# Centring the residual once per step, with b2 in the freed channel

## The chip, the core and the metric

The kernel runs on one core of a Trainium2 chip. What is measured is the device time of one execution in microseconds. Five engines work from queues of their own and meet only at semaphores: TensorE (matrix products, PE in the profile; its weight loads are PEld), VectorE (DVE), ScalarE (ACT), GpSimd (POOL) and SyncE (SP, which issues the DMAs).

## What is computed

A block of a transformer on 2 x 1024 tokens of 128 channels: a windowed attention (16 heads of 8 channels, window of 32 tokens), then eight experts of which each token takes its top two. Both parts have an adaptive layer norm ahead and a gate behind. Cut to what matters here, for the tokens `xt` that enter the experts:

```python
scores = xt @ gate_w
ew, ei = jax.lax.top_k(scores, K)                    # K = 2
ew = jax.nn.softmax(ew, axis=-1)
wE = jnp.sum(ew[None, :, :] * mask, axis=-1)         # weight of each expert, per token
h = gelu(jnp.einsum('td,edf->etf', xt, w1) + b1[:, None, :])
o = jnp.einsum('etf,efd->etd', h, w2) + b2[:, None, :]
y = _layernorm(xt[None, :, :] + o, ln_g[:, None, :], ln_b[:, None, :])   # over the 128 channels
out = jnp.einsum('et,etd->td', wE, y)
```

All eight experts are computed for every token. The layer norm takes the mean out of `xt + o`, expert by expert. The mean is linear: it can be taken out of `xt`, of `w2` and of `b2` apart, before they are summed.

## The kernel before

The tokens are worked in eight steps of 256 (two tiles of 128). `body(i)` of each engine holds the attention of step i, the projections up of step i, the front of step n = i + 1 (norm, q, k, v, scores) and the projections down of step f = i - 1. The order on each engine is written out by hand in its `body`; there is no scheduler. PSUM has eight banks: four for scores (`S`), two for everything that is turned or projected (`U`), two for the experts' sums (`zB`).

TensorE (`body`, L1106): `down(f, 0)` and the start of `down(f, 1)`, then the turns of the exponentials (`turn`, L991) with the rest of `down(f, 1)`, `turn_weights` (L1051, waits for `wexp`), `values` (L1002), the projections of step n (L922, L928, L938) with `down(f, 2)`, `out_proj` (L1067, waits for `attnT`), `down(f, 3)`, `scores` (L982) with `turn_x2` (L1078) between their halves, `gate` (L1088) and eight projections up (`up`, L876 to L878: three products each for two chunks of an expert).

`down(f, q)` makes quarter q of step f: four experts (q // 2) for one tile (q % 2), in one bank of 512 columns. `down_start` (L1026) opens the bank with three products of 512 columns: the token's high part times `center` (the identity less 1/128, repeated for four experts), its low part times `center`, and a matrix of ones times `b2_rows`, whose first two rows hold the centred b2 in a high and a low part. So the residual is centred anew in each quarter, for four experts at once. Then come the experts' own products (L1020). High and low parts are there because the operands are of type fp32r; the two parts together carry an fp32 value.

VectorE (`body`, L816) follows with h2T (L729) and its high and low part after `turn_x2`, `scale` of quarter 2, `take_gate`, `top_two`, `scale` of quarter 3 (L665), the statistics of the next step but one, four shifts (L603 and L606: row maximum, then subtract, for one bank of scores each), and at the start of the next `body` the weights (L619 to L631, which end with `wexp` and wait for `gexp`), then `zsum`, `scale` of quarter 0, q_st (L595, after the query projection), `scale` of quarter 1, the attention's normalisation and the transpose `attnT` (L708).

ScalarE runs the gelus (L489), a table load, exp 0 (L450), `gexp` (L467) and exp 1 to 3. GpSimd makes the reciprocal roots (L293, L315) and sums the experts. At the start it clears buffers with memsets, `b2_rows` among them (L281), and ScalarE casts two operands, `ones_r` and `center_r` (L499, L500), ahead of `w1_hi` (L502).

## Time and profile before

| | us |
|---|---|
| three runs, median | 245.47 (245.43 to 246.61) |
| the profiled execution, its time | 245.09 |
| its span in the profile | 243.3 |
| TensorE busy | 226.8 (93%) |
| VectorE busy | 179.3 (74%) |
| ScalarE busy | 155.5 (64%) |
| GpSimd busy | 136.1 (56%) |

The profile is of one execution. A product's end on TensorE is modelled and overlaps with the start of the next, so the pace of products is read from start to start and not from their lengths. "Idle before" in brackets is the time for which the engine stood, with the instruction that ended the wait. The chain of waits follows the last instruction back to whatever released it, step by step.

### The profile page before, as it was taken

Reading aid. Unit: us, or ns where it says so; the run is one execution under the profiler, and the core shown is the slowest. Engines: PE = TensorE matmul, PEld = TensorE weight load, DVE = VectorE, ACT = ScalarE, POOL = GpSimd, SP = SyncE. Lnnn points to the kernel's source line nnn. Section 1 sums busy time; section 2 is a strip of 40 time slices with the busy share of each in tenths; the row PEclk is TensorE's granted clock in tenths of the full one; section 3 lists DMA queues with packets and bytes.
Section 4 is the critical chain, followed back from the end, with each engine's and each line's share of the span. In section 5 each row is a group of like instructions: output and inputs, shape, how many; then the busy total and the mean of one; then the engine's idle time right before and its main releaser. Section 6 shows DMA issues by size and latency. Waiting matters only on the chain.

```text
span 243.3 us, 7802 instructions
## 1 busy us (share of the span) xinstructions
PE 226.8 (93%) x3069; PEld 198.3 (81%) x3069; DVE 179.3 (74%) x570; ACT 155.5 (64%) x419; POOL 136.1 (56%) x254
## 2 busy tenths in 40 slices
PE   7878899999999999999999999999999999889950
PEld 3555599889988899889988999889988998679950
DVE  2898778776988499777978598759968694663275
ACT  2358439844993869664984599385975498337830
POOL 8166755366814772467625771577336752476175
PEclk9999999999999999999999999999999999999995
DMA  6950000000000000000000000000000000000000
GB/s 188 355 231 3 1 3 3 1 3 4 12 14 3 3 0 22 7 0 4 22 3 3 3 1 24 5 0 3 22 5 0 3 23 4 3 0 6 19 0 23
DMA packets 5652, 6.23 MB, mean 26 GB/s; under 512 B 336, under 2 KB 5104, under 8 KB 5360
## 3 DMA queue, kind: packets, MB, share of 16 engines
q1 hardware_dynamic: 5616, 5.74, 7.4%
q8 instruction: 24, 0.39, 0.7%
q14 instruction: 12, 0.10, 0.1%
HBM read 4.68 MB, written 1.05 MB: 24 GB/s over the span
## 4 chain that ended last, share of the span: by engine, by line
PE 72%; DVE 19%; POOL 5%; issue 2%; ACT 1%; POOLq 0%; ACTq 0%; DVEq 0%
PE z L1020 16%; PE score L991 6%; PE score L982 5%; DVE q_st L595 5%; PE turns L876 5%; PE turns L877 5%; PE turns L878 5%; DVE ypart L665 3%; PE score L1002 3%; PE score L1067 2%; PE z L1042 2%; PE z L1043 2%; PE z L1044 2%; PE turns L922 2%; PE turns L1088 2%
## 5 line engine op out<-in xcount | busy, mean ns | idle before, releaser
L1020 PE MATMUL z<-w,hid 128*128 128x128 f32 x480 | 61.6, 276 | 0.0
L1020 PEld LDWEIGHTS z<-w,hid 128*128 128x128 f32 x480 | 58.8, 191 | 3.1 <-issue 1.0
L489 ACT ACTIVATE hid<-turns,pack_ffn 128x256 f32<-128x256 f32 x96 | 38.6, 518 | 27.2 <-PE turns L878 27.2
L328 POOL TENSOR_TENSOR ypart<-ypart 128x256 f32<-128x256 f32 (+1 forms) x60 | 36.1, 601 | 16.0 <-DVE ypart L665 13.0
L314 POOL TENSOR_SCALAR zvar<-zss 128x4 f32<-128x4 f32 x32 | 8.2, 256 | 60.2 <-DVE zss L651 52.2
L665 DVE SCALAR_TENSOR_TENSOR ypart<-z,zcoef,ln_gG 128x128 f32<-128x128 f32 x120 | 34.1, 340 | 1.8 <-POOL zcoef L319 1.7
L315 POOL TENSOR_TENSOR zrstd<-zvar,mhalf 128x4 f32<-128x4 f32 x32 | 32.2, 1008 | 2.7
L876 PE MATMUL turns<-h_hi,w_hi 128*128 128x256 f32 x96 | 27.8, 290 | 0.2 <-DVE h_lo L733 0.2
L878 PE MATMUL turns<-h_hi,w_lo 128*128 128x256 f32 x96 | 27.0, 281 | 0.0
L877 PE MATMUL turns<-h_lo,w_hi 128*128 128x256 f32 x96 | 27.0, 281 | 0.0
L442 ACT ACTIVATE v_bd<-turns 64x512 f32<-64x512 f32 x16 | 10.1, 632 | 20.6 <-PE turns L938 20.5
L606 DVE TENSOR_TENSOR sdif<-score,smax 128x512 f32<-128x512 f32 x32 | 22.1, 691 | 1.1
L450 ACT ACTIVATE prob<-sdif 128x512 f32<-128x512 f32 x32 | 20.1, 628 | 3.0 <-DVE sdif L606 2.8
L475 ACT ACTIVATE zsq<-z 128x128 f32<-128x128 f32 x64 | 16.8, 278 | 8.1 <-PE z L1020 8.0
L456 ACT ACTIVATE probT<-score 128x512 f32<-128x512 f32 x32 | 19.1, 596 | 4.2 <-PE score L991 3.3
L603 DVE TENSOR_REDUCE smax<-score 128x8 f32<-128x512 f32 x32 | 21.6, 675 | 0.0
L991 PE MATMUL score<-pack_proj,prob 128*128 128x128 f32 x128 | 20.6, 283 | 0.9 <-ACT prob L450 0.9
L876 PEld LDWEIGHTS turns<-h_hi,w_hi 128*128 128x128 f32 x96 | 18.1, 188 | 0.3 <-DVE h_lo L733 0.3
L877 PEld LDWEIGHTS turns<-h_lo,w_hi 128*128 128x128 f32 x96 | 18.1, 189 | 0.0
L878 PEld LDWEIGHTS turns<-h_hi,w_lo 128*128 128x128 f32 x96 | 18.1, 189 | 0.0
L991 PEld LDWEIGHTS score<-pack_proj,prob 128*128 128x128 f32 x128 | 13.9, 141 | 4.4 <-ACT prob L450 3.8
L982 PEld LDWEIGHTS score<-kT,q_st 32*128 32x128 f32 x512 | 16.3, 186 | 1.3 <-issue 1.2
(157 smaller groups left out, 506.0 us busy)
## 6 DMA issues: line engine op xcount, KB each, us to landing
w<-in_w SPq DMA_DIRECT2D x2, 1024.0 KB, 6.8
out_x<-yout SPq DMA_DIRECT2D x8, 128.0 KB, 1.8
x_tokens<-in_x SPq DMA_DIRECT2D x1, 896.0 KB, 6.6
ln_g<-in_ln_g SPq DMA_DIRECT2D x1, 512.0 KB
pack_mod<-in_pack_mod SPq DMA_DIRECT2D x1, 385.0 KB, 3.1
pack_proj<-in_pack_proj SPq DMA_DIRECT2D x1, 193.0 KB, 4.2
pack_att<-in_pack_att SPq DMA_DIRECT2D x1, 130.5 KB, 4.1
x_tokens<-in_x SPq DMA_DIRECT2D x1, 128.0 KB, 3.0
```

What stands on the lines that cost most here:

```text
L315: cf.link(g.tensor_tensor(zrstd[:, b, :], zvar[:, b, :], mhalf[:, 0:HALF], ALU.pow))
L328: cf.link(g.tensor_tensor(ypart[:, tt, at:at + n, :], ypart[:, tt, at:at + n, :], ypart[:, tt, at + n:at + 2 * n, :], ALU.add))
L489: last = a.activation(hid[:, e, c, :], up_bank(i, e)[:, c * STEP:(c + 1) * STEP], ACT.Gelu, bias=b1[:, e, c:c + 1])
L603: ca.link(v.reduce_max(smax[:, s % 2, :], sc, axis=AX))
L606: v.tensor_tensor(by_key(sdif[:, s, :]), sc, bc(smax[:, s % 2, :], 2, KEYS), ALU.subtract).then_inc(shifted, 1)
L665: last = v.scalar_tensor_tensor(ypart[:, tt, ee, :], z_bank(f, q)[:, e * D:(e + 1) * D], zcoef[:, q % 2, e:e + 1], ln_gG[:, b, ee, :], ALU ...
L876: mm(outp, a_hi, b_hi, start=True, stop=False)
L877: mm(outp, a_hi, b_lo, start=False, stop=False)
L878: return mm(outp, a_lo, b_hi, start=False, stop=True)
L982: last = mm(S[g][:, blk * KEYS:(blk + 1) * KEYS], q_st[rows[g], blk, :, :].rearrange("p h q -> p (h q)"), kT[rows[g], b, key:key + KEYS], ...
L991: last = tr(S[s][:, m * P:(m + 1) * P], prob[:, s, m * P:(m + 1) * P], ident[:, :])
L1020: last = mm(z_bank(f, q)[:, e * D:(e + 1) * D], hid[:, ee, c, tt * P:(tt + 1) * P], w2[:, ee * CH + c, :], start=False, stop=e == HALF - 1 ...
```

## The change

The residual is centred once per step instead of once per quarter. A new product `centre(i)` on TensorE, in fp32 and 256 columns wide, stands behind the fourth expert's projection up and writes the 127 first channels of the centred tokens into bank z1 (S[1] in the last step); channel 127 stays zero. Two new instructions on VectorE (`split_centred`, between shift 0 and shift 1) take it out of the bank in a high and a low part, `hc_hi` and `hc_lo`; in row 127 they set ones in both. `down_start` has two products instead of three: each part times `spread_r`, whose 127 first rows are the identity with -1 in the last column (the centred channels sum to zero, so the last is minus the sum of the others) and whose last row carries b2, its high part for `hc_hi` and its low part for `hc_lo`. Quarter 0 waits for `hc_s`. The first expert's products of quarter 1 move ahead of turn 0. At the start two memsets of `ones`, the memset of `b2_rows` and the two casts go; a cast of 128x2048 into `spread_r` takes their place, the DMAs of b2 wait for it, and the pack that holds `center` is 130 columns wider.

```diff
-            g.memset(ones[:, :], 0.0).then_inc(ones_s, 1)
-            pool.wait_ge(ones_s, 1)
-            g.memset(ones[0:2, :], 1.0)
...
-            g.memset(b2_rows[:, :, :].bitcast(fp32), 0.0)
...
-                a.activation(ones_r[:, :], ones[:, :], ACT.Copy)
-                a.activation(center_r[:, :], center[:, :], ACT.Copy)
+                a.activation(spread_r[:, :, :, :].rearrange("p a e d -> p (a e) d"), bc(spread[:, :], 1, 2 * EXPERTS),
+                             ACT.Copy).then_inc(spread_s, 1)
...
+            def split_centred(i):
+
+                dve.wait_ge(hc_done, i + 1)
+                if i > 0:
+                    dve.wait_ge(z_done, 4 * i)
+                v.tensor_scalar(hc_hi[:, :], hc_bank(i)[:, 0:STEP], units[:, 0:1], None, ALU.add).then_inc(hc_hi_s, 1)
+                dve.wait_ge(hc_hi_s, i + 1)
+                v.scalar_tensor_tensor(hc_lo[:, :], hc_bank(i)[:, 0:STEP], units[:, 1:2], hc_hi[:, :].bitcast(fp32),
+                                       ALU.add, ALU.subtract).then_inc(hc_s, 1)
...
                 if nxt:
-                    for s in range(GROUPS):
-                        shift(n, s)
+                    shift(n, 0)
+                if att:
+                    split_centred(i)
+                if nxt:
+                    shift(n, 1)
+                    shift(n, 2)
+                    shift(n, 3)
...
-                mm(by_e, h2_hi[:, f % 2, tok], bc(center_r[:, :], 1, HALF), start=True, stop=False, skip_group_check=True)
-                mm(by_e, h2_lo[:, f % 2, tok], bc(center_r[:, :], 1, HALF), start=False, stop=False, skip_group_check=True)
-                mm(by_e, ones_r[:, :], b2_rows[:, half * HALF:(half + 1) * HALF, :], start=False, stop=False,
-                   skip_group_check=True)
+                experts = slice(half * HALF, (half + 1) * HALF)
+                if q == 0:
+                    pe.wait_ge(hc_s, f + 1)
+                mm(by_e, hc_hi[:, tok], spread_r[:, 0, experts, :], start=True, stop=False, skip_group_check=True)
+                mm(by_e, hc_lo[:, tok], spread_r[:, 1, experts, :], start=False, stop=False, skip_group_check=True)
...
+            def centre(i):
+
+                if i == STEPS - 1:
+                    pe.wait_ge(x1_s, i + 1)
+                elif i > 0:
+                    pe.wait_ge(u_done, 4 * i)
+                mm(hc_bank(i)[:, 0:STEP], center[:, :], h2T[:, :], start=True, stop=True).then_inc(hc_done, 1)
...
                     down_start(f, 1)
+                    products(f, 1, 0, 1)
...
                     up(i, 3)
+                    centre(i)
                     up(i, 4)
...
-        "center": (np.eye(D) - 1.0 / D).astype(f4),
+        "center": ((np.eye(D) - 1.0 / D) * (np.arange(D) < D - 1)[None, :]).astype(f4),
+        "spread": ((np.eye(D) - (np.arange(D) == D - 1)[None, :]) * (np.arange(D) < D - 1)[:, None]).astype(f4),
+        "units": (np.arange(D) == D - 1)[:, None].astype(f4) * np.array([[1.0, 2.0]], f4),
```

What stands on the engines' queues, in three places. In these rows a line number, an operation, what it writes and reads, the size of what it writes, and in brackets the semaphores that it waits for; the line numbers are those of each kernel.

TensorE in the projections up of a middle step, at the end of the fourth expert and the start of the fifth, before (`turns1` and `turns0` are the banks of these two experts):

```order
L876 MATMUL turns1<-h2_hi,w1_hi 128x256
L877 MATMUL turns1<-h2_lo,w1_hi 128x256
L878 MATMUL turns1<-h2_hi,w1_lo 128x256
L876 MATMUL turns0<-h2_hi,w1_hi 128x256 [waits gelu_s]
L877 MATMUL turns0<-h2_lo,w1_hi 128x256
```

The same place on TensorE in the changed kernel:

```order
L891 MATMUL turns1<-h2_hi,w1_hi 128x256
L892 MATMUL turns1<-h2_lo,w1_hi 128x256
L893 MATMUL turns1<-h2_hi,w1_lo 128x256
L1107 MATMUL z1<-h2T,pack_ffn 128x256 [waits u_done]
L891 MATMUL turns0<-h2_hi,w1_hi 128x256 [waits gelu_s]
L892 MATMUL turns0<-h2_lo,w1_hi 128x256
```

The centre product stands between them, reads h2T, writes z1 and waits for `u_done`, that is for VectorE's scale of all four quarters of the step before.

TensorE at the start of a `body`, from the first opening product of quarter 0 to `turn_weights`, before (L1020 are the experts' products, L991 the turns):

```order
L1042 MATMUL z<-center_r,h_hi 128x512
L1043 MATMUL z<-center_r,h_lo 128x512
L1044 MATMUL z<-b_rows,ones_r 128x512
L1020 MATMUL z<-w,hid 128x128 x8
L1042 MATMUL z<-center_r,h_hi 128x512
L1043 MATMUL z<-center_r,h_lo 128x512
L1044 MATMUL z<-b_rows,ones_r 128x512
L991 MATMUL score<-pack_proj,prob 128x128 x4
L1020 MATMUL z<-w,hid 128x128 x4
L991 MATMUL score<-pack_proj,prob 128x128 x4
L1051 MATMUL turns<-pack_proj,wexp 8x128 x2
```

The same place on TensorE in the changed kernel (L1039 are the experts' products, L1006 the turns):

```order
L1064 MATMUL z<-spread_r,hc_hi 128x512
L1065 MATMUL z<-spread_r,hc_lo 128x512
L1039 MATMUL z<-w,hid 128x128 x8
L1064 MATMUL z<-spread_r,hc_hi 128x512
L1065 MATMUL z<-spread_r,hc_lo 128x512
L1039 MATMUL z<-w,hid 128x128 x2
L1006 MATMUL score<-pack_proj,prob 128x128 x4
L1039 MATMUL z<-w,hid 128x128 x2
L1006 MATMUL score<-pack_proj,prob 128x128 x4
L1071 MATMUL turns<-pack_proj,wexp 8x128 x2
```

One opening product of each quarter is gone, and two of the experts' products of quarter 1 have moved from behind turn 0 to before it; `turn_weights` (L1051, now L1071) keeps its place behind turn 1.

VectorE in a middle step, the four shifts and the first instruction of the weights, before:

```order
L603 TENSOR_REDUCE smax<-score 128x8 [waits scored]
L606 TENSOR_TENSOR sdif<-score,smax 128x512 [waits exped,v_att]
L603 TENSOR_REDUCE smax<-score 128x8 [waits scored]
L606 TENSOR_TENSOR sdif<-score,smax 128x512 [waits exped,v_att]
L603 TENSOR_REDUCE smax<-score 128x8 [waits scored]
L606 TENSOR_TENSOR sdif<-score,smax 128x512 [waits exped,v_att]
L603 TENSOR_REDUCE smax<-score 128x8 [waits scored]
L606 TENSOR_TENSOR sdif<-score,smax 128x512 [waits exped,v_att]
L619 TENSOR_SCALAR gden<-gexp 128x2 [waits gexp_s]
```

The same place on VectorE in the changed kernel:

```order
L603 TENSOR_REDUCE smax<-score 128x8 [waits scored]
L606 TENSOR_TENSOR sdif<-score,smax 128x512 [waits exped,v_att]
L689 TENSOR_SCALAR hc_hi<-z,pack_ffn 128x256 [waits z_done,hc_done]
L691 SCALAR_TENSOR_TENSOR hc_lo<-z,pack_ffn,hc_hi 128x256 [waits hc_hi_s]
L603 TENSOR_REDUCE smax<-score 128x8 [waits scored]
L606 TENSOR_TENSOR sdif<-score,smax 128x512 [waits exped,v_att]
L603 TENSOR_REDUCE smax<-score 128x8 [waits scored]
L606 TENSOR_TENSOR sdif<-score,smax 128x512 [waits exped,v_att]
L603 TENSOR_REDUCE smax<-score 128x8 [waits scored]
L606 TENSOR_TENSOR sdif<-score,smax 128x512 [waits exped,v_att]
L619 TENSOR_SCALAR gden<-gexp 128x2 [waits gexp_s]
```

The two new instructions stand behind the first shift; three shifts and all of the weights are queued behind them.

## Rows read from the trace of the kernel before

**Rows 1.** Busy time of each engine in one middle step, out_proj to out_proj.

```profile
133.31:159.83 26.52, 26.37 (x374) 23.93 (x374) 20.95 (x68) 18.73 (x51) 15.10 (x30) 1.00 0.03 8
```

**Rows 2.** Chain that ended last: start us, length us, engine, tile, line.

```profile
133.31 0.71 PE score L1067 x4
...
155.64 1.90 DVE q_st L595 x4
...
159.33 0.46 DVE attnT L708
...
186.36 0.71 PE score L1067 x4
```

**Rows 3.** TensorE in order of time, middle step and seventh weights: start, us, line.

```profile
134.09 0.39 PE L1043 MATMUL z<-center_r,h_lo 128*128 128x512 f32 x1
134.32 0.40 PE L1044 MATMUL z<-b_rows,ones_r 128*128 128x512 f32 x1
...
137.60 0.44 PE L1078 MATMUL turns<-pack_proj,xn 128*128 128x128 f32 x2
...
142.41 0.28 PE L876 MATMUL turns<-h_hi,w_hi 128*128 128x256 f32 x1
...
148.41 0.66 PE L991 MATMUL score<-pack_proj,prob 128*128 128x128 f32 x4
...
150.24 0.38 PE L1051 MATMUL turns<-pack_proj,wexp 128*8 128x128 f32 x2
...
154.47 0.70 PE L922 MATMUL turns<-hT,pack_proj 128*128 128x256 f32 x2
155.01 0.59 PE L928 MATMUL turns<-hT,pack_proj 128*128 128x256 f32 x2
...
203.29 0.38 PE L1051 MATMUL turns<-pack_proj,wexp 128*8 128x128 f32 x2
```

**Rows 4.** VectorE in order of time, the same middle step.

```profile
138.07 0.54 DVE L729 TENSOR_SCALAR h2T<-turns,modT 128x256 f32<-128x256 f32 x1 [0.98 <-PE turns L1078]
138.65 0.29 DVE L732 CAST h_hi<-h2T 128x256 fp32r<-128x256 f32 x1
...
141.35 1.11 DVE L665 SCALAR_TENSOR_TENSOR ypart<-z,zcoef,ln_gG 128x128 f32<-128x128 f32 x4
...
143.75 0.69 DVE L606 TENSOR_TENSOR sdif<-score,smax 128x512 f32<-128x512 f32 x1
...
147.72 0.69 DVE L606 TENSOR_TENSOR sdif<-score,smax 128x512 f32<-128x512 f32 x1
148.48 0.17 DVE L619 TENSOR_SCALAR gden<-gexp 128x2 f32<-128x2 f32 x1
...
149.99 0.18 DVE L631 TENSOR_TENSOR wexp<-wsel 128x16 f32<-128x16 f32 x1
```

**Rows 5.** ScalarE in order of time, the same middle step.

```profile
148.26 0.19 ACT L467 ACTIVATE gexp<-gdif 128x2 f32<-128x2 f32 x1
```

**Rows 6.** Waits over the whole span: who for whom, us, times, longest.

```profile
DVE gden L619 <- ACT gexp L467: 9.2, 3, 7.8
```

**Rows 7.** The start, in order of time: VectorE, GpSimd, ScalarE.

```profile
5.23 0.25 DVE L570 BATCH_NORM_AGGREGATE mv<-stats 128x2 f32<-128x6 f32 x2
6.82 0.34 DVE L575 TENSOR_SCALAR xn<-x_tokens,mv,rstd 128x128 f32<-128x128 f32 x1 [1.34 <-POOL rstd L293]
...
3.43 0.95 POOL L281 MEMSET b_rows<- 128x1024 f32 x1
...
5.77 0.22 POOL L292 TENSOR_SCALAR var<-mv 128x2 f32<-128x2 f32 x1
...
13.04 1.90 ACT L502 ACTIVATE w_hi<-w 128x2048 fp32r<-128x2048 f32 x1
16.85 0.63 ACT L450 ACTIVATE prob<-sdif 128x512 f32<-128x512 f32 x1 [1.92 <-DVE sdif L606]
```

**Rows 8.** The end of the last step, VectorE.

```profile
237.26 1.12 DVE L665 SCALAR_TENSOR_TENSOR ypart<-score,zcoef,ln_gG 128x128 f32<-128x128 f32 x4 [0.33 <-POOL zcoef L319]
```

## What the change should do to the time

> **What bounds the kernel now.** I read the busy time of one step first, then the chain of waits, then the three engines' own lists around the place that the change touches. In a middle step of 26.52 us TensorE is busy for 26.37, VectorE for 20.95, ScalarE for 18.73 [rows 1]. That looks like a TensorE bound, but the chain of waits says more [rows 2]: it leaves TensorE once in every step, from the query projection to the output projection, where q_st (155.64), scale of quarter 1, the attention normalisation and the transpose attnT (159.33) run on VectorE without a break until `out_proj` starts at 159.83. What TensorE does in these 4.2 us has room; what it does in the other 22 us counts. The step is the stretch from one `out_proj` (133.31) to the next (159.83), and these stand a period apart in all middle steps.
>
> Second, what else is as late as TensorE in the other 22 us. VectorE starts h2T at 138.07 and works through scale, top_two, stats and four shifts to 148.41 (147.72 + 0.69); gden starts at 148.48 and wexp ends at 150.17 (149.99 + 0.18) [rows 4]. `turn_weights` (L1051), which needs wexp, starts on TensorE at 150.24 [rows 3]. On ScalarE, gexp, which gden also needs and which follows the gelus, a table load and exp 0, ends at 148.45 (148.26 + 0.19) [rows 5]. So three engines reach `turn_weights` within 0.1 us of each other, and a delay on any of them moves everything behind it on TensorE: values, turn 2 and 3, the projections, then q_st and `out_proj`. How much room VectorE has before gexp: 0.03 to 0.1 us in a middle step. In the wait list VectorE waited long for gexp only three times in eight, 9.2 us with 7.8 of them in the last step, so the first and the seventh time it was 1.4 us together, some 0.7 each [rows 6]. The seventh one checks this: with 0.7 us of room on VectorE, from `out_proj` at 186.36 to `turn_weights` at 203.29 are 16.93 us, as from 133.31 to 150.24 [rows 2, 3]. VectorE is not late today, but only just.
>
> **The change, part by part.**
> *Removed from TensorE:* one of three 512-column products of each quarter. One takes 0.23 us, start to start (134.09 to 134.32) [rows 3]; 32 of them are 7.4 us. Four per step: the one of quarter 2 stands under the VectorE stretch of the chain and is worth nothing; that of quarter 3 stands between `out_proj` and `turn_x2` (137.60), so `turn_x2`, h2T and all of VectorE's list start 0.23 us earlier; those of quarters 0 and 1 stand between the projections up and `turn_weights`, 0.46 us.
> *Added on TensorE:* eight centre products, 128x256 in fp32. The nearest row is the key projection of the same form: 154.47 to 155.01, 0.54 us [rows 3]. Bounds: 0.46 (two passes at the 0.23 of a wider product) and 0.70 (the row's own length to its end). It also waits until scale of quarter 3 is done, which ends at 142.46 (141.35 + 1.11) while the fifth projection up starts at 142.41 [rows 3, 4]: 0.05 more. I take 0.59. Queued behind that wait are the four last projections up, and behind them the gelus, the table load, exp 0 and gexp: all these come 0.59 - 0.23 = 0.36 us later against `out_proj`. TensorE itself comes to `turn_weights` 0.1 us earlier than now (0.59 - 0.23 - 0.46).
> *Moved on TensorE:* the first expert of quarter 1 ahead of turn 0. It costs nothing: it fills the 0.46 us that the two shorter starts leave before exp 0 is there. Without that cover TensorE would wait about as long.
> *Added on VectorE:* two instructions of 128x256 out of PSUM, between shift 0 and shift 1. For hc_hi the nearest row is h2T, a tensor_scalar with per-partition scalars from PSUM: 0.54 us, 0.58 to the start of the next one, which waits for its result as hc_lo does [rows 4]. For hc_lo: four such instructions of 128 columns take 1.11 (0.28 each) and one instruction of 512 columns 0.69, so 256 columns lie at 0.28 + 0.41/3 = 0.42 [rows 4]; a little of that overlaps with the next, so 0.40. Sum 0.98; low 0.80 (hc_hi also at 0.4), high 1.1. By the Trainium skill (VectorE: DVE Perf Modes, the section on the TRN2 errata) such an instruction from PSUM costs 120 + 256 cycles at 0.96 GHz, an estimate of 0.39 us each or 0.78 together; the sum below would then be 1.0 us smaller; h2T with its 0.54 speaks against it. Their input is there when the centre product ends, 0.70 after 142.5 by that row, and shift 0 ends only at 144.44 (143.75 + 0.69) [rows 4], so they don't wait.
> What is queued behind them: shifts 1 to 3, then the weights, then `turn_weights`. Exp 1 to 3 stand behind gexp on ScalarE and need the shifts later than the weights do; wexp has no such room. Delay of wexp in a middle step: 0.98 - 0.23 (earlier start) - 0.1 (room before gexp) = 0.65, above the 0.36 of gexp, so VectorE decides. `turn_weights` has some hundredths of room, and I take **0.6 us per middle step**. Behind it TensorE has no gap up to the query projection, and the VectorE stretch after that follows it, so nothing takes it back.
> *The eight steps:* five middle steps (the weights of steps 1 to 5) at 0.6: 3.0. First weights: no quarter 3 stands before them, VectorE has 0.7 of room, gexp comes 0.54 later: 0.55. Seventh weights: VectorE has 0.7 of room, gexp decides: 0.35. Together +3.9.
> *Start:* the memset of b_rows, 0.95 us, leaves GpSimd's queue ahead of the first rstd, on which VectorE waits 1.34 us before xn; but the statistics themselves end at 5.48 (5.23 + 0.25), and var, rstd's first part, stands at 5.77 and can't start before them: about 0.2 us are won [rows 7]. The cast on ScalarE is now as wide as that of w_hi, 1.90 us, in place of two small ones; it is hidden by the 1.92 us that ScalarE waits before the first exp [rows 7], and without that cover it would cost up to 1.9 once. The low part of w1 on GpSimd comes as much later; its first use is behind the whole attention of step 0.
> *End:* in the last step TensorE wins 4 x 0.23 and pays 0.59, 0.3 us; but VectorE before the last scale waits only 0.33 us for its coefficients [rows 8], and what is won past that is lost there, so I take 0.2 us.
> Sum: 3.9 - 0.2 - 0.2 = **+3.5 us**. The profiled execution took 245.09 us (span 243.3 and 1.8 around it), so 248.6; the median of the three runs is 245.47, 0.38 above it, which gives 249.0. I give **248.8**. With the low ends (0.80 and 0.46) a middle step pays 0.4, and the total is 247.4; with the high ends it pays 0.8, and 250.0.
>
> **Rivals.**
> *TensorE is the bound, and VectorE's two instructions are hidden* (the other side). For it: 26.37 of 26.52 us busy. Then 32 x 0.23 - 8 x 0.59 = 2.6 us go, fewer if quarter 2's quarter of them is worth nothing: 0.8. With the start, 242.3 to 244.2; I take 243.5. It decides if the pair on VectorE takes less than 0.33 us together (0.23 regained and 0.1 of room) and the centre less than its own price; against it stand wexp and `turn_weights` 0.07 us apart. The Trainium skill (Perfetto Trace Analysis, Identifying the Most-Contended Engine) says to improve the engine of highest occupancy first, though it calls the matmul's busy share a poor measure; by that rule this change helps. The rows on which it falls are wexp and `turn_weights` [rows 3, 4].
> *It moves nothing that can be measured.* If the pair takes 0.5 us or so and the centre 0.46, gexp alone delays each step, by 0.2: some +1.2 us less 0.4, 245.9 to 246.3. For it: no row has just this form of instruction. Against: h2T is near, and it is 0.54 alone.
> *It costs more.* The centre waits for scale of quarter 3, which VectorE does late, while TensorE stands; every tenth there goes to the gelus one to one and decides once gexp is over 0.65 late, that is from 0.3 us of wait on. With 0.5 us of such wait a step pays 0.85 and the total is 250.5 or more. Against it: scale ends 0.05 us after TensorE's arrival, and both come 0.23 earlier.
>
> **How the numbers follow.** Forecast (247.4 to 250.0) 0.70, costs more 0.10, no change 0.12, faster 0.08. The range 246.6 to 250.8 leaves out the faster case and the top of the dearer one. 0.5% is 1.2 us, about what a measurement of this kernel can tell from no change: faster 0.08, same 0.12, slower 0.80.
>
> **What would show it.** In the profile of the changed kernel: `turn_weights` begins right after wexp (within 0.1 us) and some 17.5 us after `out_proj` instead of 16.93, with TensorE idle before it by over half a microsecond; gden starts right after the last sdif and not after gexp; the pair hc_hi and hc_lo takes 0.9 to 1.0 us from shift 0 to shift 1; the period of a middle step is 27.1 us. Wrong would be the forecast if the period is 26.5 or less, if hc_lo's end lies on nothing's way, or if TensorE's idle time stands before the centre product instead of before `turn_weights`.

## The result, and the profile after

| | before | after |
|---|---|---|
| median of six runs, us | 246.06 (245.43 to 247.11) | 249.04 (248.38 to 249.94) |
| profiled execution, us | 245.09 | 248.38 |
| its span | 243.3 | 246.5 |

The changed kernel takes 1.0118 times as long, with a 95% interval of 1.0094 to 1.0143: it is slower, by 1.2%. The prediction had 248.8 and a range of 246.6 to 250.8. The sum came out, but some of its terms did not, and two groups of misses cancel. Single executions of one kernel scatter by over a microsecond, and those of the kernel before lie in two groups 1.2 us apart (245.43 to 245.51 and 246.61 to 247.11), so tenths of a microsecond are read inside the traces and not from medians. Since the eight `out_proj` can be found in either trace, the 3.2 us between the spans can be divided: 0.18 lie before the first `out_proj` (26.33 against 26.15), 0.36 between the first and the second, 2.22 in the five middle steps, 0.33 in the seventh, 0.11 behind the last.

One middle step of the changed kernel, `out_proj` to `out_proj` (us, then TensorE, its weight loads, VectorE, ScalarE, GpSimd with the number of instructions, the granted clock, DMA), answers to [rows 1]: TensorE has lost 0.22 us of work, VectorE has gained 0.79, and the step is 0.45 longer.

```profile
135.19:162.16 26.97, 26.15 (x373) 23.69 (x373) 21.74 (x70) 18.96 (x51) 15.01 (x30) 1.00 0.03 8
```

The chain that ended last, in the same step (start, length, engine, tile, line), answers to [rows 2]:

```profile
146.01 0.49 DVE hc_hi L689
...
150.28 0.69 DVE sdif L606
...
152.39 0.19 DVE wexp L631
...
152.62 0.38 PE turns L1071 x2
```

In a middle step of the kernel before, the chain left TensorE only for q_st to attnT; over the whole span VectorE had 19% of it, TensorE 72%. Now it also runs on VectorE from h2T on through scale, statistics, the first shift, hc_hi, hc_lo and the three other shifts to wexp, and comes back to TensorE at `turn_weights` (L1071); q_st to attnT follow as before. Over the whole span VectorE has 42%, TensorE 37%. That is the new wait.

TensorE in the same step answers to [rows 3]. The centre product is L1107; the next projection's second product stands at 144.83, and in the old order it would have stood at 144.17 (0.12 behind the one that would have started at 144.05). The bracket is the idle time and what ended it.

```profile
139.25 0.44 PE L1098 MATMUL turns<-pack_proj,xn 128*128 128x128 f32 x2
...
144.18 0.70 PE L1107 MATMUL z<-h2T,pack_ffn 128*128 128x256 f32 x2
...
144.83 0.28 PE L892 MATMUL turns<-h_lo,w_hi 128*128 128x256 f32 x1
...
152.62 0.38 PE L1071 MATMUL turns<-pack_proj,wexp 128*8 128x128 f32 x2 [0.43 <-DVE wexp L631]
```

VectorE, answering to [rows 4]. From hc_hi to the next shift are 0.91 us, and gden follows the last sdif without a gap:

```profile
139.73 0.54 DVE L739 TENSOR_SCALAR h2T<-turns,modT 128x256 f32<-128x256 f32 x1 [0.75 <-PE turns L1098]
...
146.01 0.47 DVE L689 TENSOR_SCALAR hc_hi<-z,pack_ffn 128x256 fp32r<-128x256 f32 x1
146.52 0.48 DVE L691 SCALAR_TENSOR_TENSOR hc_lo<-z,pack_ffn,hc_hi 128x256 fp32r<-128x256 f32 x1
146.92 0.68 DVE L603 TENSOR_REDUCE smax<-score 128x8 f32<-128x512 f32 x1
...
150.28 0.69 DVE L606 TENSOR_TENSOR sdif<-score,smax 128x512 f32<-128x512 f32 x1
150.89 0.16 DVE L619 TENSOR_SCALAR gden<-gexp 128x2 f32<-128x2 f32 x1
```

ScalarE, answering to [rows 5]: behind the centre the sixth gelu waits, and gexp ends at 150.69, just ahead of gden's start.

```profile
145.62 0.84 ACT L489 ACTIVATE hid<-turns,pack_ffn 128x256 f32<-128x256 f32 x2 [0.46 <-PE turns L893]
...
150.50 0.19 ACT L467 ACTIVATE gexp<-gdif 128x2 f32<-128x2 f32 x1
```

The waits over the whole span (who for whom, us in total, times, longest) answer to [rows 6]. TensorE now stands before `turn_weights` in seven steps; in the kernel before it did in none. The last line is the centre's weight load, which waits for VectorE's scale.

```profile
DVE gden L619 <- ACT gexp L467: 6.9, 2, 6.5
...
PE turns L1071 <- DVE wexp L631: 2.7, 7, 0.4
...
PEld z L1107 <- DVE ypart L665: 1.0, 6, 0.2
```

The start answers to [rows 7]: ScalarE's wide cast, behind which w1's cast now stands, w1's low part on GpSimd, and the tokens of step 1 on VectorE. The last line is of the kernel before: there the tokens took 0.65 us, now 1.45.

```profile
12.52 1.91 ACT L499 ACTIVATE spread_r<-pack_ffn 128x2048 fp32r<-128x2048 f32 x1
...
16.31 4.98 POOL L351 TENSOR_TENSOR w_lo<-w,w_hi 128x512 fp32r<-128x512 f32 x4 [1.02 <-ACT w_hi L502]
...
20.61 1.45 DVE L575 TENSOR_SCALAR xn<-x_tokens,mv,rstd 128x128 f32<-128x128 f32 x2
...
20.70 0.65 DVE L575 TENSOR_SCALAR xn<-x_tokens,mv,rstd 128x128 f32<-128x128 f32 x2
```

The end answers to [rows 8]: GpSimd's first and last zvar, VectorE's last scale.

```profile
233.50 0.20 POOL L314 TENSOR_SCALAR zvar<-zss 128x4 f32<-128x4 f32 x1 [6.32 <-ACT zsq L475]
...
238.46 0.19 POOL L314 TENSOR_SCALAR zvar<-zss 128x4 f32<-128x4 f32 x1
...
240.23 1.13 DVE L665 SCALAR_TENSOR_TENSOR ypart<-score,zcoef,ln_gG 128x128 f32<-128x128 f32 x4
```

### The profile page after: what moved, and what is told of

Its sections match the earlier page's. It is cut to its first block, busy times and chain, and to the rows that moved or that the text cites. A ratio compares the mean times of both kernels' runs of the same rounds, so it can differ in the third digit from the quotient of the medians.

```text
span 246.5 us, 7796 instructions
## 1 busy us (share of the span) xinstructions
PE 224.9 (91%) x3053; PEld 196.2 (80%) x3053; DVE 186.9 (76%) x586; ACT 158.4 (64%) x418; POOL 135.3 (55%) x251
## 4 chain that ended last, share of the span: by engine, by line
DVE 42%; PE 37%; issue 8%; ACT 5%; POOL 5%; DMA 1%; POOLq 0%; DVEq 0%; ACTq 0%
DVE ypart L665 8%; PE z L1039 8%; DVE smax L603 6%; DVE q_st L595 5%; PE score L997 3%; PE score L1017 3%; PE score L1006 3%; DVE wsel L624 3%; DVE sdif L606 2%; ACT hid L489 2%; PE score L1087 2%; POOL zrstd L315 2%; PE turns L937 2%; PE turns L891 2%; PE z L898 1%
## 5 line engine op out<-in xcount | busy, mean ns | idle before, releaser
L1039 PEld LDWEIGHTS z<-w,hid 128*128 128x128 f32 x480 | 59.9, 191 | 3.7 <-issue 1.0
L1039 PE MATMUL z<-w,hid 128*128 128x128 f32 x480 | 62.7, 276 | 0.0
L489 ACT ACTIVATE hid<-turns,pack_ffn 128x256 f32<-128x256 f32 x96 | 39.1, 489 | 30.6 <-PE turns L893 30.6
L315 POOL TENSOR_TENSOR zrstd<-zvar,mhalf 128x4 f32<-128x4 f32 x32 | 32.9, 1029 | 2.7
L891 PE MATMUL turns<-h_hi,w_hi 128*128 128x256 f32 x96 | 29.3, 305 | 0.2 <-DVE h_lo L743 0.2
L1006 PE MATMUL score<-pack_proj,prob 128*128 128x128 f32 x128 | 20.2, 280 | 0.9 <-ACT prob L450 0.9
L575 DVE TENSOR_SCALAR xn<-x_tokens,mv,rstd 128x128 f32<-128x128 f32 x32 | 10.4, 364 | 9.7 <-POOL rstd L345 8.5
```

Of the source, the lines that this page charges most:

```text
L315: cf.link(g.tensor_tensor(zrstd[:, b, :], zvar[:, b, :], mhalf[:, 0:HALF], ALU.pow))
L489: last = a.activation(hid[:, e, c, :], up_bank(i, e)[:, c * STEP:(c + 1) * STEP], ACT.Gelu, bias=b1[:, e, c:c + 1])
L891: mm(outp, a_hi, b_hi, start=True, stop=False)
L1006: last = tr(S[s][:, m * P:(m + 1) * P], prob[:, s, m * P:(m + 1) * P], ident[:, :])
L1039: last = mm(z_bank(f, q)[:, e * D:(e + 1) * D], hid[:, ee, c, tt * P:(tt + 1) * P], w2[:, ee * CH + c, :], start=False, stop=e == HALF - 1 ...
```

## The experiments

The theory: `turn_weights` needs wexp, and wexp waits for the later of two lists: VectorE's (scale, shifts, and now the pair) and the one that ends with gexp (the projections up with the centre among them, gelus, table load, exp 0). In the changed kernel VectorE is later by 0.2 us. Rivals: the centre product alone is the cost; the pair alone is; TensorE's work is the bound.

All runs in one table. Period: from one `out_proj` to the next in a middle step. To the weights: from `out_proj` to `turn_weights` in that step. End: from the last `out_proj` to the end of the span. The end holds the last transfer, which alone differs by up to 0.35 us from trace to trace. Ratio: to the kernel before, run beside it; it carries 0.2 to 0.4% of uncertainty. Total: the ratio times 246.06, with the range that was expected.

| kernel | period | to the weights | end | ratio (95%) | total, us (expected) |
|---|---|---|---|---|---|
| before | 26.52 | 16.93 | 30.77 | 1 | 246.06 |
| after | 26.97 | 17.43 | 30.88 | 1.0118 (1.0094 to 1.0143) | 249.0 |
| e1_no_pair | 26.87 | 17.26 | 30.90 | 1.0090 (1.0057 to 1.0124) | 248.3 (247.8 to 248.7) |
| e2_no_centre | 26.96 | 17.43 | 30.45 | 1.0078 (1.0047 to 1.0109) | 248.0 (248.0 to 248.8) |
| e3_neither | 26.30 | 16.70 | 30.46 | 0.9971 (0.9948 to 0.9994) | 245.4 (244.3 to 245.6) |
| e4_stats_early | 26.87 | 17.26 | 30.92 | 1.0112 (1.0079 to 1.0145) | 248.8 (247.8 to 248.7) |
| e5_spread_late | 26.97 | 17.43 | 30.89 | 1.0112 (1.0075 to 1.0150) | 248.8 (248.4 to 248.9) |
| e6_cheap | 26.70 | 17.08 | 30.64 | 1.0048 (1.0025 to 1.0071) | 247.2 (246.2 to 247.1) |
| e7_late | 26.31 | 16.78 | 30.70 | 0.9966 (0.9947 to 0.9986) | 245.2 (245.6 to 246.5) |
| e8_best | 26.31 | 16.77 | 30.42 | 0.9942 (0.9921 to 0.9963) | 244.6 (245.1 to 246.0) |
| e9_right | 26.31 | 16.76 | 30.42 | 0.9946 (0.9925 to 0.9966) | 244.7 (244.1 to 245.2) |
| e10_right_pack | 26.30 | 16.75 | 30.40 | 0.9931 (0.9906 to 0.9956) | 244.4 (some 244.3) |
| e11_pack | 26.97 | 17.43 | 30.87 | 1.0112 (1.0080 to 1.0144) | 248.8 (248.4 to 249.0) |
| e12_before_moves | 26.53 | 16.94 | 30.82 | 0.9990 (0.9968 to 1.0012) | 245.8 (245.4 to 246.1) |

By total, e4 and e6 came out a tenth above their ranges, e7 and e8 four to five tenths below theirs.

### Pair and centre, each with and without the other

**e1_no_pair**, the pair only in step 0:

```diff
-                if att:
+                if i == 0:
                     split_centred(i)
...
-                    pe.wait_ge(hc_s, f + 1)
+                    pe.wait_ge(hc_s, 1)
```

> The changed kernel with the pair hc_hi, hc_lo made only in step 0; the openers of later steps use those old values, so the residual is left out of their result. Two limits (the theory): wexp waits for the later of VectorE's list and gexp. In the changed kernel gexp ends 0.2 us before VectorE is ready for gden, so taking 0.91 us off VectorE wins only some 0.15 to 0.2 us per middle step: period 26.8 instead of 26.97, gden right after gexp, first and seventh weights unchanged (there gexp decides already). Total 249.0 - 0.9 = 248.2, between 247.8 and 248.7. If VectorE alone is the cost (gexp hidden), the period falls by the whole 0.91 to 26.1 and the total to 244.5. If the centre's product alone is the cost, nothing changes: 249.0.

ScalarE, VectorE and TensorE before `turn_weights` (this step's `out_proj` is at 136.37):

```profile
151.67 0.19 ACT L467 ACTIVATE gexp<-gdif 128x2 f32<-128x2 f32 x1
...
150.55 0.69 DVE L606 TENSOR_TENSOR sdif<-score,smax 128x512 f32<-128x512 f32 x1
151.89 0.17 DVE L619 TENSOR_SCALAR gden<-gexp 128x2 f32<-128x2 f32 x1 [0.65 <-ACT gexp L467]
...
153.63 0.38 PE L1071 MATMUL turns<-pack_proj,wexp 128*8 128x128 f32 x2 [0.27 <-DVE wexp L631]
```

The last sdif starts at 14.18 us of the step instead of 15.09, so 0.91 us are gone from VectorE. But gden now waits 0.65 us for gexp, which is where it was, and `turn_weights` comes only 0.17 earlier. Of these the period keeps 0.10, a little less than the 0.15 to 0.2 expected. The pair is not the whole cost, as it would be if gexp were hidden.

**e2_no_centre**, the centre product only in step 0:

```diff
-                dve.wait_ge(hc_done, i + 1)
+                dve.wait_ge(hc_done, 1)
...
-                    centre(i)
+                    if i == 0:
+                        centre(i)
```

> The changed kernel with the centre's product made only in step 0; in later steps the pair is made of whatever the bank holds, so the residual is left out of their result. Two limits: VectorE still decides in the middle steps, so their period stays at 26.95, although the gelus, exp 0 and gexp come 0.55 to 0.6 us earlier; only the seventh weights, where gexp decides, gain some 0.3, and the last step up to 0.4. Total 248.5, between 248.0 and 248.8. If the centre's product is the cost, the period falls to 26.3 or 26.4 and the total to 245.3 or so. If VectorE alone is the cost: as the two limits, 248.5 to 249.

The same three places (`out_proj` at 135.22):

```profile
149.96 0.19 ACT L467 ACTIVATE gexp<-gdif 128x2 f32<-128x2 f32 x1
...
150.91 0.16 DVE L619 TENSOR_SCALAR gden<-gexp 128x2 f32<-128x2 f32 x1
...
152.64 0.38 PE L1071 MATMUL turns<-pack_proj,wexp 128*8 128x128 f32 x2 [0.76 <-DVE wexp L631]
```

Gexp comes 0.57 us earlier (14.74 of the step instead of 15.31) and nobody is served: gden follows the last sdif as before, `turn_weights` keeps its 17.43, and TensorE, with 0.6 us less to do, stands for 0.76 instead of 0.43. The centre alone is not the cost either. The seventh step, where there are no statistics and gexp decides, gained 0.49 (26.01 against 26.50), and the end 0.43; the total is a little below what was expected for that reason.

**e3_neither**, both edits together:

> The changed kernel with neither the pair nor the centre's product after step 0 (the residual is left out of the result from then on): what is left is the shorter openings alone. Two limits: both come 0.23 us earlier than in the kernel before, so a middle step takes 26.52 - 0.23 = 26.3, and the openings of quarters 0, 1 and 2 bring nothing; first weights and the start stay as in the changed kernel (+0.5 together). Total 245.0, between 244.3 and 245.6, although TensorE loses 7.4 us of work against the kernel before; far below the sum of the two single removals (0.9 + 0.5 off 249.0 would be 247.6). If TensorE's work is the bound, each of four openings counts in each step: 26.52 - 0.9 = 25.6 and 241 or less.

The same three places (`out_proj` at 133.31):

```profile
148.05 0.19 ACT L467 ACTIVATE gexp<-gdif 128x2 f32<-128x2 f32 x1
...
147.50 0.69 DVE L606 TENSOR_TENSOR sdif<-score,smax 128x512 f32<-128x512 f32 x1
148.27 0.17 DVE L619 TENSOR_SCALAR gden<-gexp 128x2 f32<-128x2 f32 x1
...
150.01 0.38 PE L1071 MATMUL turns<-pack_proj,wexp 128*8 128x128 f32 x2 [0.27 <-DVE wexp L631]
```

Period 26.30, as expected; both lists are 0.2 us ahead of the kernel before, and gden starts at 14.96 of the step, where it started at 15.17. The four kernels form a square: 16.70 to the weights with neither, 17.43 with the pair, 17.26 with the centre, 17.43 with both. With both it is the larger of the two single ones and not their sum. Taken alone from the changed kernel, the pair is worth 0.10 per step and the centre 0.01; taken together they are worth 0.67. This kernel also answers the rival that TensorE is the bound: it has four openers of 0.23 us less per step than the kernel before, 0.92 in all, and gains 0.22, what the one opener of quarter 3 is worth.

**e4_stats_early**, the pair stays, and other work leaves VectorE's list (in step 0 the statistics stay where they were):

```diff
                     add_attn(i)
+                if 0 < i < STEPS - 2:
+                    dve.wait_ge(stats2, i + 1)
+                    stats_front(n + 1)
...
                     scale(f, 3)
-                if i + 2 < STEPS:
+                if i == 0:
                     stats_front(n + 1)
```

> The whole changed kernel, with the statistics of the step after next moved on VectorE from behind scale of quarter 3 into the 1.2 us that it idles before xn2, in the five middle steps: 0.67 us leave the stretch from h2T to wexp, and the pair stays in it. Two limits: gexp takes over as in the run without the pair, 0.15 to 0.2 per middle step: period 26.8, total 248.2 (247.8 to 248.7). If VectorE alone is the cost: period 26.3, total 245.7. If the pair costs for another reason than VectorE's time (where it stands), nothing changes: 249.0.

VectorE, with the moved statistics, and gden (`out_proj` at 135.55):

```profile
137.56 0.49 DVE L567 BATCH_NORM_STATS2 stats<-x_tokens 128x6 f32<-128x128 f32 x2
...
151.07 0.17 DVE L619 TENSOR_SCALAR gden<-gexp 128x2 f32<-128x2 f32 x1 [0.39 <-ACT gexp L467]
```

To the hundredth this is e1: period 26.87, weights at 17.26, although the pair is done in full. It is VectorE's time that counts, and gexp caps what can be won with it. (Ratio 1.0112 against e1's 1.0090, with the middle steps at one pace: this shows how far the ratios can be trusted.)

### Both limits lowered

**e6_cheap**: e4, and the centre of two f32r products; the casts stand in the order of e5 below:

```diff
-                mm(hc_bank(i)[:, 0:STEP], center[:, :], h2T[:, :], start=True, stop=True).then_inc(hc_done, 1)
+                mm(hc_bank(i)[:, 0:STEP], center_r[:, :], h2_hi[:, i % 2, :], start=True, stop=False)
+                mm(hc_bank(i)[:, 0:STEP], center_r[:, :], h2_lo[:, i % 2, :], start=False, stop=True).then_inc(hc_done, 1)
```

> The whole changed kernel with both limits lowered: statistics moved as in the run before (VectorE), and the centre's product made of two f32r products of 256 columns, of h2_hi and h2_lo, in place of one in fp32 (0.24 us instead of 0.54). Two limits: VectorE needs 0.91 - 0.67 = 0.24 us more than the run with neither pair nor centre, gexp 0.3 to 0.35 more; period 26.30 + 0.3 = 26.6 (26.5 to 26.65), total 246.6 (246.2 to 247.1). The move of the statistics alone brought 0.1 per step, the removal of the whole centre 0.01, so by adding up single gains this run would have a period of 26.86 and 248.8.

```profile
150.82 0.17 DVE L621 TENSOR_SCALAR gden<-gexp 128x2 f32<-128x2 f32 x1 [0.19 <-ACT gexp L468]
```

Period 26.70: far below the 26.86 that adding up single gains gives, and 0.05 above the range. Gexp decides, and the two short products with their place among the projections cost it 0.4 us against e3 (15.12 against 14.74 of the step), where 0.3 to 0.35 were expected.

**e7_late**: nothing of the centring stands before a gelu any more. The centre goes into quarter 0's products, the pair behind shift 3, the openers behind the turns (the diff's core). In this kernel and the next each of the first products opens its columns anew, so that parts of quarters 0 and 1 don't reach the result; the work is the same.

```diff
-                    down(f, 0, 0)
-                    down(f, 0, 1)
-                    down_start(f, 1)
-                    products(f, 1, 0, 1)
+                    down_wait(f, 0)
+                    products(f, 0, 0, HALF // 2, True)
+                    centre(f)
+                    products(f, 0, HALF // 2, HALF, True)
+                    down_wait(f, 1)
+                    products(f, 1, 0, HALF // 2, True)
...
                     turn(i, 0)
...
-                    down(f, 1, 0, begun=True)
+                    opener(f, 0, False, 0, HALF).then_inc(z_done, 1)
...
                     turn(i, 1)
+                if ffn and att:
+                    opener(f, 1, False, 0, HALF // 2)
+                    opener(f, 1, True, HALF // 2, HALF)
```

> As the run before, and the centre's product goes behind the first half of quarter 0's products (into the bank of the seventh projection up), the pair behind the last shift, and the openers of quarters 0 and 1 behind the turns 0 and 1. Now nothing of the centring stands before a gelu. Two limits: gexp as in the run with neither (period 26.30), VectorE 0.24 later than that: period 26.45 to 26.55, total 246.0 (245.6 to 246.5). If TensorE's new order costs of itself (openers late), the period is above 26.6.

Period 26.31, 0.14 below the low end. I had set VectorE 0.24 behind e3 (pair less statistics) and had left out its own room: an instruction can start 0.61 us after the start of the last sdif (150.28 to 150.89 in the changed kernel), while in e3 gden started 0.77 after it, held by gexp. With these 0.16 VectorE is 0.08 late, and that is what the weights show (16.78 against 16.70); the period keeps 0.01 of it. The centre, the pair and the openers moved together in this run, and which of the three moves won how much was not tried.

**e8_best**: e7, and gidf's cast goes from VectorE to GpSimd:

```diff
-                v.tensor_copy(gidf[:, :, :], gidx[:, :, 0:2])
...
+                g.tensor_copy(gidf[:, :, :], gidx[:, :, 0:2]).then_inc(gidf_s, 1)
```

> As the run before, and the cast of the expert numbers (gidf) moves from VectorE to GpSimd: 0.17 us less between h2T and wexp on VectorE. Two limits: VectorE 0.07 above gexp: period 26.35 to 26.4, total 245.5 (245.1 to 246.0), a little faster than the kernel before. If GpSimd's cast is late for the weights, VectorE waits for it and the period is 26.5 or more.

The period stays at 26.31. Gden starts 0.09 earlier in the step (14.97 against 15.06), but TensorE's openers end no earlier, and `turn_weights` stands right behind them: again, time taken from a list that is not alone in deciding brings nothing. The shorter end in the table is the last transfer: `yout` is finished 28.2 us after the last `out_proj` in e7 and in e8.

**e9_right**: e8 with the whole computation (one product opens the bank; the openers of quarter 1 go undivided):

```diff
-                                  w2[:, ee * CH + c, :], start=opened and c == 0, stop=not opened and e == HALF - 1 and c == CH - 1,
+                                  w2[:, ee * CH + c, :], start=opened and e == 0 and c == 0, stop=not opened and e == HALF - 1 and c == CH - 1,
```

> The order of the run before with the whole computation: only the first product of quarters 0 and 1 opens its bank, and everything after it adds to it, the late openers too. The same instructions at the same places, so the same time: period 26.31 and a ratio of 0.994 to the kernel before, 244.6 where that takes 246.06 (244.1 to 245.2). Two limits: the centring then costs nothing in a middle step, and what is left is the 0.2 us that the shorter opening of quarter 3 brings. If the late openers cost more when they add to what is there, the period is above 26.4.

The end of the pair, gden, gexp, and TensorE up to `turn_weights` (L1089; `out_proj` at 134.20):

```profile
148.76 0.48 DVE L700 SCALAR_TENSOR_TENSOR hc_lo<-turns,pack_ffn,hc_hi 128x256 fp32r<-128x256 f32 x1
149.17 0.16 DVE L629 TENSOR_SCALAR gden<-gexp 128x2 f32<-128x2 f32 x1
...
148.94 0.19 ACT L476 ACTIVATE gexp<-gdif 128x2 f32<-128x2 f32 x1
...
150.72 0.40 PE L1079 MATMUL z<-spread_r,hc_lo 128*128 128x512 f32 x1
150.95 0.38 PE L1089 MATMUL turns<-pack_proj,wexp 128*8 128x128 f32 x2
```

Hc_lo, gexp (ends at 149.13) and TensorE's openers now arrive together, as the three engines did in the kernel before, and 0.2 us earlier. As a whole this kernel beats both, by 0.5% (0.3 to 0.8) the kernel before and by 1.7% the changed one (0.9946 to 1.0118, by way of the kernel before). Inside the traces, from the first `out_proj` to the end of the span, it takes 215.6 us where the kernel before takes 217.2.

**e12_before_moves**: whether the two moves would have served the old arithmetic as well. The kernel before with the edits of e4 and of e8.

> The kernel before with the two moves that lighten VectorE (statistics of the step after next into the idle time before xn2, in the middle steps; gidf on GpSimd): 0.84 us less on VectorE between h2T and wexp. Two limits: gexp is only 0.03 to 0.1 us behind VectorE there, so that it decides, and almost nothing is won: period 26.45 to 26.52, total 245.9 where the kernel before takes 246.06 (245.4 to 246.1). If VectorE were the only limit, the period would fall by up to 0.8 to 25.7 and the total by 4.

```profile
148.85 0.17 DVE L627 TENSOR_SCALAR gden<-gexp 128x2 f32<-128x2 f32 x1 [0.80 <-ACT gexp L475]
```

Gden waits 0.80 us for gexp (`out_proj` at 133.67): nearly all of the 0.84 us taken from VectorE is lost in that wait, the period is 26.53 and the ratio 0.9990. So e9's gain doesn't come from the moves but from the shorter openers, once their price stands where both lists have room.

### The start

**e5_spread_late**, the wide cast behind that of w1:

```diff
-                a.activation(spread_r[:, :, :, :].rearrange("p a e d -> p (a e) d"), bc(spread[:, :], 1, 2 * EXPERTS),
-                             ACT.Copy).then_inc(spread_s, 1)
                 act.wait_ge(loaded_w1, 16)
                 a.activation(w1_hi[:, :, :, :], w1[:, :, :, :], ACT.Copy).then_inc(w1_hi_s, 1)
+                a.activation(spread_r[:, :, :, :].rearrange("p a e d -> p (a e) d"), bc(spread[:, :], 1, 2 * EXPERTS),
+                             ACT.Copy).then_inc(spread_s, 1)
```

> The whole changed kernel, with the wide cast of spread moved on ScalarE from ahead of the cast of w1 to behind it. Theory of the start: the cast made w1's low part on GpSimd start 0.95 us later, so that it still ran while VectorE normalised the tokens of step 1, and that instruction pair took 1.45 us instead of 0.65. Expected: the low part starts at 15.2 to 15.4 us again, the pair takes 0.65, the first hT of step 1 and q_st come 0.3 us earlier than in the changed kernel (measured from the first hT); the period of the middle steps stays 26.97. Total 248.7, between 248.4 and 248.9. If GpSimd is not the reason, the pair keeps its 1.4 us and the total stays at 249.0.

ScalarE's cast of w1 and the low part:

```profile
15.09 1.91 ACT L500 ACTIVATE w_hi<-w 128x2048 fp32r<-128x2048 f32 x1 [2.60 <-DMA w<-in_w]
...
17.07 4.99 POOL L351 TENSOR_TENSOR w_lo<-w,w_hi 128x512 fp32r<-128x512 f32 x4 [1.80 <-ACT w_hi L500]
```

Missed: the low part starts at 17.07 and the tokens take 1.55 us. In this execution ScalarE waited 2.60 us for w1 itself, so the cast in front was not what held it. TensorE's granted clock, 1.00 in the changed kernel's trace, was 0.50 from 16 to 18 us of this one, so that its start can't be set against that one.

**e11_pack**, spread in a transfer of its own behind w2, its cast in ScalarE's idle time of step 0:

```diff
             sp.dma_start(whole(w2), t["w2"]).then_inc(loaded_w2, 16)
+            load_pack("spread", loaded_spread)
...
                     gelu_table()
+                if i == 0:
+                    act.wait_ge(loaded_spread, 16)
+                    a.activation(spread_r[:, :, :, :].rearrange("p a e d -> p (a e) d"), bc(spread[:, :], 1, 2 * EXPERTS),
+                                 ACT.Copy).then_inc(spread_s, 1)
```

> The changed kernel with that alone: spread in a transfer of its own behind w2, its cast in step 0. Theory of the start, second form: w1's low part on GpSimd was late for two reasons, the cast ahead of it and w1's own landing behind a pack that is 65 KB larger; while it runs, VectorE's tokens of step 1 don't get done. Expected: the cast of w1 starts within 0.5 us of the copies of v, with no wait for its transfer of over 0.5 us; the low part ends before VectorE reaches the tokens of step 1, and these take 0.65 us; from the first hT to the second out_proj 46.0 us instead of 46.3; period 26.97, total 248.7 (248.4 to 249.0). If w1 lands late for another reason, the wait for it stays, as in the run with the late cast (2.6 us), and the tokens take 1.4 us or more.

The low part, the tokens, TensorE's idle products ahead of turn 0, and a window of the start (columns as above; the granted clock stands behind GpSimd):

```profile
15.23 4.96 POOL L353 TENSOR_TENSOR w_lo<-w,w_hi 128x512 fp32r<-128x512 f32 x4
...
20.59 0.64 DVE L579 TENSOR_SCALAR xn<-x_tokens,mv,rstd 128x128 f32<-128x128 f32 x2
...
15.33 3.19 PE L902 MATMUL z<-idle 128*128 128x512 bf16 x7 [0.22 <-issue]
18.32 0.53 PE L1010 MATMUL score<-pack_proj,prob 128*128 128x128 f32 x2
...
16.50:18.50 2.00, 2.00 (x6) 0.87 (x5) 1.97 (x4) 1.07 (x2) 2.00 (x2) 0.50 0.00 0
```

Half of it came: the low part ends at 20.19, before VectorE gets to the tokens, and these take 0.64 us again. The gain did not come: the second hT stands at 22.55, as in the changed kernel (22.59), and from the first hT to the second `out_proj` are still 46.3 us. In this execution TensorE was at half its clock from 16.5 to 18.5 us (granted 0.50, that is 1.2 GHz; 1.00 in the changed kernel's trace; in both it had been busy for 2.0 of the 3 us from 12 to 15), its idle products took 3.19 us instead of 1.90, and turn 0 started at 18.32 instead of 17.44. So this run does not confirm by itself the 0.3 us that the start lost between the two traces.

Two traces of other runs do better: in e1 the wide cast stands ahead of that of w1, in e7 behind it, and up to the tokens their starts run alike (first hT at 9.22 in both, granted clock 1.00 from 8 to 24 us). The tokens in e1, then in e7:

```profile
22.11 1.40 DVE L575 TENSOR_SCALAR xn<-x_tokens,mv,rstd 128x128 f32<-128x128 f32 x2
...
22.12 0.64 DVE L577 TENSOR_SCALAR xn<-x_tokens,mv,rstd 128x128 f32<-128x128 f32 x2
```

The low part starts at 17.77 in e1 and at 16.77 in e7, and the second hT stands at 24.04 and 23.83. So the place of the cast costs 0.2 us there; e6 and e9, which have it behind as e7, repeat it (second hT at 23.83 and 23.86). In e8 the tokens took 0.62 and the second hT still came at 24.03, with the granted clock at 0.50 from 17 to 19 us, as in e11.

**e10_right_pack**: e9 with the edit of e11.

> As the run before, and spread comes in a transfer of its own behind w2 and is cast on ScalarE in step 0 while it waits for the first projection up. Nothing of it stands then before w1, its cast and its low part. Expected: 0.0 to 0.3 us less than the run before, 244.3 where the kernel before takes 246.06; the period stays 26.31.

Ratio 0.9931 against e9's 0.9946, with intervals that overlap: not told apart. What the larger pack does to w1 stays open: in the runs in which ScalarE waited for w1's transfer, its cast started at 15.09 (e5), 14.64 (e6) and 13.90 (e8) with the large pack and at 13.06 with the small one (e11), which is one run.

## Why the prediction came out, point by point

**What bounds the kernel: right.** Three engines arrive within 0.15 us of each other before `turn_weights`, and TensorE's 26.37 of 26.52 us busy is no bound: in e3 0.92 us of its work per step left and 0.22 came back. The Trainium skill (Perfetto Trace Analysis, Identifying the Most-Contended Engine) says to optimize the engine of highest occupancy first, and to judge TensorE's room by its weight loads; these are the highest too (23.93 us of 26.52). Taken as a forecast, the rule would have led astray here; e3 decides against it.

**Openers: right.** Turn_x2 starts 4.06 us after `out_proj` instead of 4.29, 0.23 earlier; quarters 0, 1 and 2 bring nothing.

**The pair: 0.91 where I took 0.98.** Start to start hc_hi took 0.51 and hc_lo 0.40; the h2T row was the right neighbour, a little too dear. (It has two pointer operands where hc_hi has one; that this is the reason was not tried.) By the Trainium skill (VectorE: DVE Perf Modes, the section on the TRN2 errata) the two would have taken 0.78 together, an estimate; the rows go against it by 0.13, nearly all of it at hc_hi, whose follower waits for its result.

**The room before gexp: 0.15 where I took 0.1.** I read VectorE's readiness from the end of the last sdif (0.69 after its start); the next instruction can start 0.61 after it. The delay of wexp by my terms is then 0.91 - 0.23 - 0.15 = 0.53, and the weights came 0.50 later. That is what makes a middle step 0.45 instead of 0.6: the two sizes, and 0.05 that is won back behind the weights, where I had said nothing is. In e1 it goes the other way (0.17 at the weights, 0.10 in the period): when gexp decides, ScalarE's square, zss and xn behind it are as late, and turn_x with them. The traces bear this out: from `turn_weights` to the next `out_proj` are 9.59 to 9.62 us where gexp decides (before, e1, e3, e4, e6, e12) and 9.53 to 9.55 in the others.

**The centre: the sum right, its two parts not.** I took 0.54 for the product and 0.05 for its wait. In step 0, where it waits for nothing, the next projection's second product stands at 37.03 where it would have stood at 36.61 by the pace before: 0.42, below my low bound of 0.46. In a middle step it moves it by 0.66 (144.17 to 144.83), so that some 0.2 are wait for scale of quarter 3 (the wait list has 0.17 a step). ScalarE's way from the first gelu to exp 0 grew by 0.58, and gexp came 0.36 later, as worked out; e1 shows that second limit directly, 0.33 at the weights. The rival in which the centre's wait costs more was nearer than its 0.10: it needed 0.3 us of wait, and there were 0.2.

**First and seventh weights.** The seventh: 0.33, forecast 0.35. The first: 0.36 in place of 0.55, because the centre costs 0.42 there and not 0.54, and gexp comes 0.36 later after `out_proj` (16.38 against 16.02).

**The start: the wrong sign, +0.2 for -0.2.** The step that failed is "it is hidden by the 1.92 us that ScalarE waits before the first exp". On ScalarE it is: 0.52 us of that wait are left. What I gave one sentence, the low part of w1 that comes as much later on GpSimd, is where it came out: not through its user, but because VectorE's tokens of step 1 don't get done while it runs. The memset's part was 0.11 instead of 0.2. The price of the late tokens is 0.27 in the traces of the two kernels (1.98 against 1.71 from their start to the second hT) and 0.2 between e1 and e7.

**The end: +0.1 for -0.2.** TensorE did win: the last squares come 0.45 earlier after `out_proj`. But GpSimd sets the pace there: four times zvar, zrstd and zcoef, 1.65 us each without a gap from 233.50 on, and that chain begins 0.24 later than before, because it waits for the squares behind gexp on ScalarE, which the centre delays by as much. The last scale wins 0.12, and the last transfer took 0.2 more. Without the centre (e2) the end is 0.43 shorter.

So the 3.0 of the middle steps were 2.2 and the 0.55 of the first weights 0.36, while the start and the end, together -0.4 in the forecast, were +0.3: misses of -1.0 and +0.7 against each other. The path and the two limits were right, the sizes less so; that the sum came within 0.3 us of the result is luck.

## What to carry to other kernels

Where several engines arrive at one wait within tenths, an edit that takes work from one and gives some to two others costs what the later of the two is pushed back, whatever the busy shares say; and taking either price away alone shows almost nothing, so test them together before calling a cost harmless. If such an edit is wanted, first find where each new piece has room: here the same arithmetic was 1.2% slower or 0.5% faster, through no more than the places of the centre, the pair and the openers, a cheaper centre, and the statistics and a small cast moved off the late list. An instruction that is hidden on its own engine still delays what another engine does with its output, and that engine may stand in the way of a third.

## What the runs showed of the hardware

VectorE and GpSimd in the start: the two instructions that normalise the tokens of step 1 (both operands in SBUF) took 0.62 to 0.66 us in the six executions in which GpSimd's low part of w1 had ended before, and 0.95 to 1.82 in the others, where it was still at work or had ended less than 0.1 us before. One by one it is plainer. In the changed kernel, GpSimd's last piece of the low part, the first of the two, GpSimd's next instruction, and the second of the two:

```profile
20.01 1.28 POOL L351 TENSOR_TENSOR w_lo<-w,w_hi 128x512 fp32r<-128x512 f32 x1
20.61 0.76 DVE L575 TENSOR_SCALAR xn<-x_tokens,mv,rstd 128x128 f32<-128x128 f32 x1
21.24 0.73 POOL L301 TENSOR_TENSOR x_tokens<-x_tokens,b_oG 128x256 f32<-128x256 f32 x1
21.30 0.76 DVE L575 TENSOR_SCALAR xn<-x_tokens,mv,rstd 128x128 f32<-128x128 f32 x1
```

Either ends 0.08 us behind the GpSimd instruction that ran when it started. So do 20 of the 28 such instructions in all 14 traces, 0.08 to 0.09 us behind, whichever of the two GpSimd instructions it was; seven met none and took 0.33 to 0.34, and the last took 0.34 beside one that ended before it. The Trainium skill (SBUF — State Buffer, SBUF: two separate sides) tells of a port pair that VectorE and GpSimd share as a lock for whole instructions. The traces agree with that; that it is this lock was not tried by itself.

The starts of the 14 traces are not alike even where the kernels are. The first hT stands at 8.0 to 8.4 us in eight of them and at 9.2 in six. In the later ones the eight products with w_mod and the eight after them take 1.84 and 2.06 us instead of 1.02 and 1.14 (1.09 in e5); why is not settled here, since the granted clock of that stretch is given as 1.00 in both. In five traces the granted clock was 0.50 for some three microseconds of the start (e4 and e12 between 7 and 11 us, e5, e8 and e11 between 15 and 20).
